# Vision tower on one core: own semaphores for the record scatters, another order of the expert table, the x statistics two tiles ahead

### What is the reference?

```python
# x: 64 images of 3x128x128, that is 4096 tokens of 768 pixels (64 per image)
h = tok(x)                          # layernorm, @ W.T (256) + b, layernorm
h = h + attn(layernorm(h))          # 16 heads of 16 over the 64 tokens of an image
q = layernorm(h)
h = h + q + 0.5 * ffn(q)            # layernorm, 256 -> 1024 silu -> 256, weights kept as integers with scales
q = layernorm(h)
h = h + q + gated_mix(rms(q))       # u, v of 512, Toeplitz mixing over the images, 512 -> 256
q = layernorm(h)
s = sigmoid(q @ router_w.T) + bias  # 16 experts in 4 groups: the top 2 groups, then the top 4 experts
h = h + routed(q) + shared(q)       # each expert: 256 -> 256 (gate, up) -> 256; shared: 256 -> 512 -> 256
```

### What does the change do?

- First stage: the lists of VectorE and GpSimd put the statistics of x two tiles ahead of the rest (before: one). `key_bias`, which waits for the weights, moves behind `h0_made`. All four broadcast rows are loaded ahead of the second x tile and counted on `rows_in`, which VectorE waits for ahead of `tok_b`; `weights_in` now counts qkv_w, qkv_b and proj_w only.
- Second stage: the record scatters of even and odd items count on semaphores of their own; GpSimd waits after item n for the records of item n - 1. `recs_free` starts at 1 and no longer at 2.
- End of the second stage: the expert table (`slot_experts`) is a step of its own at the end of VectorE's list, one turn later; `slot_lists` runs ahead of `shared_out`; `turn_recs` runs on TensorE ahead of the shared down product, and the wait for the row numbers behind it.
- Third stage: ScalarE copies an expert's weights (`weights_of`) before it copies the turned rows (`x_turned`).

```diff
@@ -501,21 +496,21 @@
                 sp.dma_start(xT_in[:, j % G].rearrange("p k t -> p (k t)"), io["xT"][span((g * G + j) * P, P), :]
                              ).then_inc(x_loaded[j % G], 16)
 
-            def tok_row(dst, src):
+            def row(dst, src):
                 sp.dma_start(dst, src.rearrange("(a n) -> a n", a=1).to_broadcast([P, src.shape[0]])
-                             ).then_inc(tok_b_in, 16)
+                             ).then_inc(rows_in, 16)
 
             sp.dma_start(tok_w[:].rearrange("p k n -> p (k n)"), io["tok_w"]).then_inc(tok_in, 16)
             sp.dma_start(ln1_gb[:, 0, :], io["ln1_g"]).then_inc(tok_in, 16)
             sp.dma_start(ln1_gb[:, 1, :], io["ln1_b"]).then_inc(tok_in, 16)
             load_x(0, 0)
-            tok_row(tok_b[:], io["tok_b"])
+            row(tok_b[:], io["tok_b"])
             row(ln2_g[:], io["ln2_g"])
             row(ln2_b[:], io["ln2_b"])
+            row(proj_b[:], io["proj_b"])
             load_x(0, 1)
             sp.dma_start(qkv_w[:].rearrange("p k n -> p (k n)"), io["qkv_w"]).then_inc(weights_in, 16)
             sp.dma_start(qkv_b[:], io["qkv_b"]).then_inc(weights_in, 16)
-            row(proj_b[:], io["proj_b"])
             load_x(0, 2)
             sp.dma_start(proj_w[:].rearrange("p k n -> p (k n)"), io["proj_w"]).then_inc(weights_in, 16)
             load_x(0, 3)
@@ -727,9 +722,9 @@
                                    ALU.subtract, ALU.mult).then_inc(an_done, 1)
 
             pipeline(pool, GROUPS, G, [
-                (lambda g, j: rstd(g, 1, j, var_done[1]), 1),
-                (lambda g, j: rstd(g, 2, j, var_done[2]), 1),
-                (a_normed, 1), (with_bias, 1),
+                (lambda g, j: rstd(g, 1, j, var_done[1]), 2),
+                (lambda g, j: rstd(g, 2, j, var_done[2]), 2),
+                (a_normed, 2), (with_bias, 2),
                 (lambda g, j: rstd(g, 0, j, var_done[0]), 0)])
 
 
@@ -814,8 +809,8 @@
                         rec = recs[:, j % 2, t, k, :]
                         pool.indirect_dma_start(
                             recs_dram, bass.IndirectOffsetOnAxis(ap=rec[:, 0:1], axis=0),
-                            rec[:, 1:3].bitcast(F32), None).then_inc(recs_scattered, 16)
-                at_least(pool, recs_scattered, (item(g, j) + 1) * (16 * TOP * H))
+                            rec[:, 1:3].bitcast(F32), None).then_inc(recs_scattered[j % 2], 16)
+                at_least(pool, recs_scattered[(j - 1) % 2], (g * (B_PER // 2) + (j + 1) // 2) * (16 * TOP * H))
                 pool.sem_inc(recs_free, 1)
 
             pool.wait_ge(recs_begun, 32)
@@ -823,7 +818,9 @@
                                             (scatter, 4)])
 
 
-            pool.wait_ge(blocks_known, 1)
+            for k in range(2):
+                pool.wait_ge(recs_scattered[k], ITEMS // 2 * (16 * TOP * H))
+            pool.wait_ge(tables_known, 1)
             for c in range(2):
                 pool.indirect_dma_start(slot_recs[:, c, :], None, recs_dram.rearrange("(b x) c -> b (x c)", x=P),
                                         bass.IndirectOffsetOnAxis(ap=block_rows[:, c:c + 1], axis=0)
@@ -998,7 +995,7 @@
                                ).then_inc(d_read["xgT"], 1)
 
             act.wait_ge(experts_in, 32)
-            act.wait_ge(experts_known, 1)
+            act.wait_ge(tables_known, 2)
 
             def weights_of(g, j):
                 t = g * GD + j
@@ -1014,14 +1011,14 @@
                 at_least(act, d_read["gu"], d_made(g, "gu", j) - G)
                 act.activation(act_g[:, j % G, :], ps[:, b, 0:FE], ACT.Silu).then_inc(act_g_done, 1)
 
-            pipeline(act, D_TURNS, GD, [(x_turned, X_LAG), (weights_of, X_LAG), (gated, GU_LAG)], peel=D_TURNS)
+            pipeline(act, D_TURNS, GD, [(weights_of, X_LAG), (x_turned, X_LAG), (gated, GU_LAG)], peel=D_TURNS)
 
         @block.vector
         def _(dve):
 
             for stored in h1_stored + h3_stored + sh_stored + xm_stored:
                 dve.sem_inc(stored, 16)
-            dve.sem_inc(recs_free, 2)
+            dve.sem_inc(recs_free, 1)
 
             dve.wait_ge(setup, 12)
             dve.tensor_reduce(head_parity[:], head_parity4[:].rearrange("p g c -> p c g"), AX.X,
@@ -1036,7 +1033,7 @@
             for k in range(KX):
                 dve.scalar_tensor_tensor(out=tok_wc[:, k, :], in0=ps[:, 0, 0:DIM], scalar=-1.0 / PIX,
                                          in1=tok_wc[:, k, :], op0=ALU.mult, op1=ALU.add).then_inc(tok_weights, 1)
-            dve.wait_ge(tok_b_in, 16)
+            dve.wait_ge(rows_in, 16 * 4)
             dve.wait_ge(tok_sums, 2)
             dve.tensor_tensor(tok_b[:], tok_b[:], ps[:, 1, 0:DIM], ALU.add).then_inc(tok_weights, 1)
             dve.wait_ge(tok_weights, 2 * KX + 1)
...
@@ -1124,8 +1121,8 @@
 
             def dequantise(g, j):
 
-                if isinstance(g, int) and g * G + j in (12, 14):
-                    w, scales = ((fc1_w, sh_gu), (fc2_w, uv_w))[(g * G + j - 12) // 2]
+                if isinstance(g, int) and g * G + j in (11, 13):
+                    w, scales = ((fc1_w, sh_gu), (fc2_w, uv_w))[(g * G + j - 11) // 2]
                     w, scales = (x[:].rearrange("p k n -> p (k n)") for x in (w, scales))
                     at_least(dve, quant_in, 64)
                     for half in (slice(0, F0), slice(F0, 2 * F0)):
@@ -1133,8 +1130,8 @@
                                                  in1=scales[:, half], op0=ALU.add, op1=ALU.mult
                                                  ).then_inc(dequantised, 1)
 
-            pipeline(dve, GROUPS, G, [(o_normed, 5), (less_max, 4), (key_bias, 1), (tok_stats, 1),
-                                      (h1_made, 5), (h0_made, 1), (dequantise, 1), (x_stats, 0)], peel=4)
+            pipeline(dve, GROUPS, G, [(o_normed, 6), (less_max, 5), (tok_stats, 2), (h1_made, 6), (h0_made, 2),
+                                      (key_bias, 2), (dequantise, 2), (x_stats, 0)], peel=4)
 
 
             dve.wait_ge(b_weights_in, 16 * 14)
@@ -1351,14 +1348,26 @@
                 do(dve.tensor_tensor(my_block[:], my_block[:], my_start[:], ALU.subtract))
 
                 do(dve.tensor_scalar(my_block[:], my_block[:], float(EXPERTS * BLOCKS), None, ALU.min))
-                dve.tensor_copy(block_rows[:], my_block[:]).then_inc(blocks_known, 1)
-
+                dve.tensor_copy(block_rows[:], my_block[:]).then_inc(tables_known, 1)
+
+            def slot_experts(g, j):
+
+                if not (isinstance(g, int) and item(g, j) == ITEMS - 1):
+                    return
+
+                def do(ins):
+
+                    cn[0] += 1
+                    ins.then_inc(vec_chain_c, 1)
+                    dve.wait_ge(vec_chain_c, cn[0])
+
+                ends = ends_b
                 along = [P, SLOT_TILES, EXPERTS]
                 do(dve.tensor_tensor(ends_at, ends[:].unsqueeze(1).to_broadcast(along),
                                      tile_no[:].unsqueeze(2).to_broadcast(along), ALU.is_le))
                 do(dve.tensor_reduce(tile_e[:], ends_at, AX.X, ALU.add))
                 do(dve.tensor_scalar(tile_e[:], tile_e[:], float(EXPERTS - 1), None, ALU.min))
-                dve.tensor_copy(tile_expert[:], tile_e[:]).then_inc(experts_known, 1)
+                dve.tensor_copy(tile_expert[:], tile_e[:]).then_inc(tables_known, 1)
 
             def slot_lists(g, j):
 
@@ -1373,8 +1382,8 @@
             dve.wait_ge(router_b_in, 16)
             pipeline(dve, B_TURNS, B_PER, [
                 (norm_h2, 2), (stats_h1, 0), (choose, 4), (shared_hidden, SHARED_LAG), (h3_made, 3), (place, 4),
-                (slot_tables, 4), (shared_out, SHARED_LAG),
-                (norm_h1, 0), (norm_h3, 3), (v_bias, 2), (h2_made, 1), (gated, 2), (slot_lists, 6)], peel=2)
+                (slot_tables, 4), (slot_lists, 6), (shared_out, SHARED_LAG),
+                (norm_h1, 0), (norm_h3, 3), (v_bias, 2), (h2_made, 1), (gated, 2), (slot_experts, 5)], peel=2)
 
 
 
...
@@ -1639,20 +1648,30 @@
                         ins = pe.transpose(ps[:, b, at_:at_ + P],
                                            slot_recs[:, c, :].rearrange("p (x w) -> p w x", w=2)[:, what, :], ident[:])
                 ins.then_inc(slot_recs_turned, 1)
-                pe.wait_ge(rows_done, 2)
 
             b_stage = {"fc1": fc1, "xxT": turn("xxT", xx, xx_done), "gu": shared_gate_up, "o": o_out,
                        "down": shared_down, "v": v_out, "u": u_out, "fc2": fc2, "n2T": turn("n2T", n2, n2_done),
                        "xmT": turn("xmT", xm, xm_done), "mix": mix, "router": router,
                        "count": count}
             pe.wait_ge(c_consts, C_CONSTS)
-            pipeline(pe, B_TURNS, B_PER, [(b_stage[name], lag) for name, lag in B_STEPS] + [(turn_recs, 6)], peel=2)
+            def rows_read(g, j):
+                if isinstance(g, int) and item(g, j) == ITEMS - 1:
+                    pe.wait_ge(rows_done, 2)
+
+            b_steps = []
+            for name, lag in B_STEPS:
```

(26 more changed lines are left out.)

### Where does the old version spend its time?

One profiled execution on the slowest core, in us unless ns is written; L12 is line 12 of the kernel. 1 busy time (PEld: TensorE's weight loads), 2 busy tenths in 40 slices (PEclk: granted clock), 3 DMA queues, 4 the chain that ended last, 5 costly groups with the idle time before them and its releaser, 6 DMA issues.

```text
span 1543.1 us, 30231 instructions
## 1 busy us (share of the span) xinstructions
PE 1401.4 (91%) x10516; PEld 1211.9 (79%) x10516; DVE 777.7 (50%) x1928; ACT 643.6 (42%) x1314; POOL 832.7 (54%) x1049
## 2 busy tenths in 40 slices
PE   6999999975999999999999999879999989999990
PEld 5888888864777788888888887768988888888880
DVE  5777777741375756666666655732322222222320
ACT  1555555551322333333333332205655555555550
POOL 4444444412445545555555534335888888888872
PEclk8999999986999899999999999989999999999995
DMA  7532232206010111111110011413455444445557
GB/s 283 173 126 88 92 95 95 88 15 252 0 35 21 28 28 28 29 28 28 27 28 24 18 24 24 132 35 66 84 84 84 84 84 85 83 83 83 84 81 120
DMA packets 74939, 113.88 MB, mean 74 GB/s; under 512 B 15249, under 2 KB 59922, under 8 KB 74066
## 3 DMA queue, kind: packets, MB, share of 16 engines
q0 software_dynamic: 36000, 42.36, 16.7%
q1 hardware_dynamic: 34226, 65.99, 14.0%
q10 hardware_dynamic: 4608, 4.20, 0.8%
HBM read 75.80 MB, written 40.90 MB: 76 GB/s over the span
## 4 chain that ended last, share of the span: by engine, by line
PE 53%; DMA 28%; DVE 6%; issue 5%; POOL 4%; ACT 2%; SPq 1%; POOLq 0%; DVEq 0%; ACTq 0%
PE ps L1541 16%; PE ps L1534 16%; DMA odd_out<-o_w,slot_rows 13%; DMA out<-o_w,slot_rows 13%; PE ps L1420 5%; PE ps L1440 3%; PE ps L1487 2%; PE ps L1503 2%; PE ps L1451 2%; PE ps L1476 2%; PE ps L1583 1%; PE ps L1527 1%; PE ps L1464 1%; DMA recs_dram<-recs 1%; POOL recs_dram L815 1%
## 5 line engine op out<-in xcount | busy, mean ns | idle before, releaser
L1669 PE MATMUL ps<-fc_w 128*128 128x128 f32 x2304 | 280.9, 275 | 2.0 <-ACT fc_w L1007 2.0
L1669 PEld LDWEIGHTS ps<-fc_w 128*128 128x128 f32 x2304 | 268.7, 192 | 2.3 <-issue 2.2
L1385 DVE TENSOR_TENSOR uv_w<-uv_w,ps 128x256 f32<-128x256 f32 x144 | 60.7, 421 | 320.6 <-ACT uv_w L1015 318.3
L843 POOL DMA_INDIRECT fc_w<-xm_dram,slot_rows x144 | 141.6, 984 | 63.5 <-issue 40.6
L1007 ACT ACTIVATE fc_w<-expert_gu 128x1024 f32 x144 | 152.2, 1057 | 51.2 <-issue 51.2
L748 POOL TENSOR_TENSOR b_var<-b_mv,eps_col 128x2 f32<-128x2 f32 x48 | 9.9, 207 | 286.4 <-DVE b_mv L1149 211.6
L815 POOL DMA_INDIRECT recs_dram<-recs x128 | 128.9, 1007 | 60.4 <-issue 46.2
L1686 PE MATMUL ps<-expert_d,uv_w 128*128 x576 | 148.3, 380 | 0.2 <-DVE uv_w L1385 0.2
L1541 PE MATMUL ps<-work,sh_gu 128*128 128x256 f32 x512 | 119.8, 395 | 10.0 <-DVE work L1226 9.2
L857 POOL DMA_INDIRECT out<-o_w,slot_rows x72 | 114.3, 1588 | 24.4 <-issue 21.4
L857 POOL DMA_INDIRECT odd_out<-o_w,slot_rows x72 | 114.3, 1587 | 23.8 <-issue 21.7
(11 more groups left out here) (207 smaller groups left out, 2646.5 us busy)
## 6 DMA issues: line engine op xcount, KB each, us to landing
expert_gu<-in_x SPq DMA_DIRECT2D x32, 384.0 KB, 3.1
expert_gu<-in_xT SPq DMA_DIRECT2D x32, 384.0 KB, 3.0
h_dram<-work ACTq DMA_DIRECT2D x32, 128.0 KB, 1.7
work<-h_dram SPq DMA_DIRECT2D x32, 128.0 KB, 2.8
out<-work SPq DMA_DIRECT2D x32, 128.0 KB, 2.4
xm_dram<-work SPq DMA_DIRECT2D x32, 128.0 KB, 2.4
odd_out<-work SPq DMA_DIRECT2D x32, 128.0 KB, 2.4
expert_d<-in_expert_d SPq DMA_DIRECT2D x1, 4096.0 KB, 16.2
```

Of the source, the lines that this page charges most:

```text
L843: pool.indirect_dma_start(xg[:, j % G, :], None, xm_dram, bass.IndirectOffsetOnAxis(ap=slot_rows[:, t:t + 1], axis=0)).then_inc(gathered[j ...
L1385: dve.tensor_tensor(hT[:, j % G].rearrange("p k t -> p (k t)"), act_g[:, j % G, :], ps[:, b, FE:2 * FE], ALU.mult).then_inc(d_read["gu"], 1)
L1669: ins = pe.matmul(ps[:, b, c * P:(c + 1) * P], w_now[:, j % 2, k, c * P:(c + 1) * P], xgT[:, j % G, k, :], start=(k == 0), stop=(k == KD - 1))
```

### What were the times without the change?

| what | before |
|---|---|
| time, median of 3 (lowest to highest) | 1540.67 us (1540.34 to 1541.45) |
| the profiled execution: own time | 1544.8 us |
| its span in the profile | 1543.1 us |
| PE, POOL, DVE, ACT busy, share of the span | 91%, 54%, 50%, 42% |
| chain that ended last, by engine | PE 53%, DMA 28%, DVE 6%, issue 5%, POOL 4%, ACT 2% |
| in it: odd_out and out <- o_w, slot_rows (DMA, third stage) | 13% and 13% |
| mean granted TensorE clock | 0.962 |

### What was expected?

It took TensorE to bound the first two stages and the row scatters' pace the third, so gains came only at the seams: 1540.7 - 4 - 5 - 1 - 1 = 1529.7, about 1530 us, range 1523 to 1537 us.

### Did it help?

Change in run time: -1.5%.

| | before | changed |
|---|---|---|
| time, median (lowest to highest) | 1540.68 us (1540.34 to 1541.45, 4 runs) | 1517.62 us (1516.44 to 1520.54, 4 runs) |
| the profiled execution: own time, and its span | 1544.8 us, 1543.1 us | 1516.44 us, 1514.7 us |
| PE, POOL, DVE, ACT busy | 91%, 54%, 50%, 42% | 92%, 55%, 50%, 42% |
| chain: PE, DMA, DVE, issue, POOL, ACT | 53, 28, 6, 5, 4, 2% | 57, 28, 5, 5, 3, 1% |
| mean granted TensorE clock | 0.962 | 0.970 |

The change takes 23.1 us, ratio 0.9854 with interval 0.9839 to 0.9869. The prediction said 1530 us, 1523 to 1537: right in direction, but less than half of the size.

What follows compares the result with a forecast made beforehand.

Steps and rivals of the forecast that it cites:

- The scatters: Second stage: two scatter semaphores let GpSimd go on without its own records' landing; TensorE idles only 13 us, so 1 us.
- The expert table: End of second stage: its two large instructions, moved behind the shared expert's output copy, leave the chain; 5 us less.
- The transposes of the records without a wait: End of second stage: earlier record scatters let turn_recs stand before the last shared products without a wait; no size given.
- The first stage: Start: earlier token and x statistics bring the first a_n transpose from 26.83 to 22 to 23 us; 4 us less.
- ScalarE's order: Start of third stage: the 1.06 us weight copy, put ahead of x_turned, is off the chain; 1 us.
- The way to a slower time: Second stage: recs_free from 1 makes choose wait; 16 items lose some 1 us each, end 1546 us; slower 0.03.

### Why the prediction missed the size

**The main cause.** The largest single part of the 23.1 us is that GpSimd no longer stands for the landing of the records that it has just scattered. Put into the kernel before alone, that change took the time from 1539.59 to 1530.68 us: 8.9 us by the medians, and 9.2 to 17.9 us by the interval of the ratio, 0.9912 (0.9884 to 0.9940). In the trace it took 12.8 us between the mixing products of the first and of the last item, 541.8 us and not 554.6. Taken out of the changed kernel, it cost 19.9 us: 10.7 in the same stretch of the trace, and 7.2 at the end of the second stage, where late records undo in part what the moved expert table gains. The rest lies ahead of the first mixing products, where the two kernels do the same.

**The scatters, forecast at 1 us: the step that failed.** The prediction bounded them by TensorE's idle time in the second stage, 13 us in 600, and gave 1. The mechanism was named rightly, the term was mis-sized, for two reasons. First, the mean over the stage hid where TensorE isn't the limit. The shared expert joins only at the eighth turn; until then an item is worth some 29 us of TensorE and not 39, and the loop of GpSimd's scales, VectorE's norms and TensorE's products sets the pace. In the kernel before, GpSimd stood 6.5 and 7.6 us after the eighth scatter of the first two items that have records, at 487 and 520 us, and the scales of the next item waited behind that stand; the items came 33.3, 34.2 and 42.6 us apart, with the change 29.2, 29.2 and 39.3. Behind the eleven later items of the even part GpSimd stood 5.9 to 7.6 us each time, 73 us in all, and that cost nothing: the distance is 39.3 us in both kernels. Second, idle time isn't the whole price of a wait. TensorE stood 5.6 us in all around these items of the kernel before, and lost 12. The granted clock was 0.87 there between 480 and 520 us, and 1.00 in the same window with the scatters changed: part of the stretch ran at 1.2 GHz and not at 2.4, and products at the lower clock count as busy. The Trainium skill, TensorE: Matmul & The Clock Gate, in What's actually happening, says that the clock follows how busy the engine has lately been; these rows agree.

**The expert table, forecast at 5 us.** The mechanism was right, and the forecast is not refuted: put in front again the table cost 7.3 us by the medians and 4.6 by the ratios to each comparison's own runs of the kernel before. In the trace the wait grew by 5.6 us, from 2.88 to 8.46, which is what the table's four instructions take. The next 32 products took 9.04 us and not 7.14, but in two other traces they took 8.83 and 10.11 us behind a short wait, so that part is not shown to be the table's.

**The transposes of the records without a wait.** Right, with 0.20 us, but only because of the scatters: with these put back TensorE stood 3.94 us there. So the end of the second stage has two paths of nearly one length, the table ahead of the shared expert's copy, and the landing of the last records ahead of their transposes. From item 15's mixing products to the third stage the kernel before took 85.3 us; with the scatters alone 85.1; with all of the change but the scatters 84.6; with all but the table's move 84.8; with the whole change 77.4, and 80.3 in the trace with the first stage's lists put back. So neither change alone shows a gain there, and together they give 5 to 8 us. Some 3 us of these figures are the clock at single items. The move of the transposes ahead of the shared down product, which came with the table's, was not tried alone.

**The first stage, forecast at 4 us.** Right: the first transpose of the normalised tile a_n moved from 26.83 to 23.09 us, 0.1 outside the 22 to 23 forecast, the steady tiles by 4.2 us, and with the lists put back the first transpose was back at 26.79 us and the kernel took 4.9 us more by the medians, 2.0 by the ratios. The steady tiles kept their 9.6 us. The loads changed along with the lists weren't tried by themselves.

**ScalarE's order, forecast at 1 us.** From the first transposes to the first product of the third stage it is 2.61 us in both traces with the old order and 0.88 to 0.89 us in all four with the new one, 1.7 us less. It wasn't run alone, and it is near what the times can tell.

**The way to a slower time.** VectorE's choice of the experts was to wait for the issue of the item before, 1 us an item. It didn't show: with the scatters alone changed no item came later than in the kernel before.

**The sum.** By the medians, the scatters alone 8.9, the table with them 7.3, the lists 4.9 and by the trace ScalarE 1.7 make 22.8 us, beside 23.1 measured. That they meet so closely is in part luck: by the ratios the same terms are 13.5, 4.6, 2.0 and 1.7, 21.8 us beside 22.5, and each of the first three is uncertain by 4 to 5 us. Both ways the scatters are the largest term. What stays open is why the stretch from the fourth tile to the second stage took between 308.3 and 311.1 us in the traces of six kernels whose steady tiles are alike. The 2.6 us that the changed kernel seems to gain there against the kernel before stand against 0.8 us when it is held against its version with the old lists. Of the 2.6 us, 1.6 are one of the last tiles, which took 10.95 us in the two traces with the old loads, at a granted clock of 0.83 between 318 and 328 us, and 9.3 us in all four with the new loads; whether the loads or chance decide that, no run here separates.

Why two semaphores are needed: the Trainium skill, DMA: Bandwidth & Descriptors, in Why a DMA increments its semaphore by 16 and not by 1, says that with two transfers in flight on one semaphore a count can be reached by pieces of the later one before the earlier has landed, and wants a semaphore for each slot in flight. Waiting for the item before while the next is in flight is that case; no run here shows the failure. The Trainium skill, DMA: Bandwidth & Descriptors, in Anatomy of one DMA — SWDGE (gpsimd) path, gives some 2.0 us of fixed cost to a transfer and puts most of it to the confirmation of the write. Here GpSimd stood 5.9 to 7.6 us after an item's last issue, and 13.1 us while the 4 MB load of expert_d ran; the measurement decides, and one transfer's price is too small a bound for eight in a row.

### What carries over to other kernels?

Don't bound a wait's price by an engine's mean busy share or idle time over a stage: list the distance between one repeated step and the next, item by item, and look at the items where they differ from the even ones, as a rule those where the pipeline isn't full. An engine that waits for the landing of its own transfer holds up all that stands behind it in its list; let it wait for the one before, on a semaphore of its own. And where two paths of nearly one length end at the same place, ask what is left of a gain on one of them while the other stays: here each change alone showed nothing at the end of the second stage, and both together 5 to 8 us.

### What did the runs show of the hardware?

A stand of TensorE can cost more than its own length, and the length alone doesn't settle how much. In the kernel before, 5.6 us of stands at three items went with 12 us lost, at a granted clock of 0.87 in the first 40 us around them. At the end of the second stage the same 32 products took 9.27, 8.92 and 9.04 us behind stands of 8.4 to 8.5 us, and 7.14, 8.83 and 10.11 us behind stands of 2.8 to 2.9.

The landing of eight scatters of 128 records of 8 bytes each took 5.9 to 7.6 us after the last issue in the kernel before while the DMA engines were some 10% busy, and 13.1 us beside a load of 4 MB.
